# The transform along h with the table as weights instead of the images

### What is the reference?

```
x = group_norm(x)                              # (4, 64, 256, 256), 32 groups
xf = rfft2(instance_norm(x), norm='forward')   # only rows -32..31, columns 0..31 are used
q, k, v = (spectral_conv(xf, w) for w in ...)  # 8 x 8 low frequencies
att = softmax(q k^T) v                         # between the 64 images of a batch
att = instance_norm(att) + x
mix = irfft2(xf(instance_norm(att)) * mix_w)   # 32 x 32 frequencies, back to 256 x 256
out = x + (instance_norm(instance_norm(mix + skip * instance_norm(att))) + att)
```

### Which lines change?

The transform along h now has the table as weights and moves the images. A quad's matmul takes a piece of 32 table columns (32 sines, or 32 cosines) as weights and moves 256 columns of an image; four such pieces (two images of a pair, sine and cosine) write four quarters of the 128 partitions of one PSUM bank. The result has frequencies on the partitions and w along the row, so it is copied to a buffer YS, turned by four 128 x 128 transposes for each quad (`turn_rows`), and copied once more into Y. The copy to YS is ScalarE's, but in the first batch it is DVE's.

The 65th row (cosine 32) has no place in the four quarters. `edge` gathers it in the bank psY[1] over the whole batch: its weights are 32 columns that are zero but for one, another one for each quad, so that each quad adds its images to rows of their own. At the batch's end `turn_edge` turns the rows, and `keep_edge` copies them to Y before and after.

As psY[1] is held the whole batch, the second part of the coefficients (`late_part`) moves to psT[1], its work on DVE (`second_part`) to the start of the next step, and its waits on TensorE to other places. QT moves into an unused part of Y. In Y the order of the 65 numbers changes, and the readers' indices with it. The diff is cut to its core.

```diff
-    fwd = np.zeros((128, HC, 128))
+    fwd = np.zeros((128, HC, 2, NV))
+    edge = np.zeros((128, HC, QUADS + NV - 1))
     for a in range(HC):
         h = 2 * p + a
-        fwd[:, a, 0:NV + 1] = np.cos(ang(h, np.arange(NV + 1)))
-        fwd[:, a, NV + 1:SHARE] = np.sin(ang(h, np.arange(1, NV + 1)))
+        fwd[:, a, 0], fwd[:, a, 1] = np.sin(ang(h, np.arange(1, NV + 1))), np.cos(ang(h, np.arange(NV)))
+        edge[:, a, QUADS - 1] = np.cos(2 * np.pi * ((NV * h) % 256) / 256)
...
+        def row_bank(nb, k):
+            if nb == 0:
+                return (psY[0], psP[0])[k % 2]
+            return psP[0] if k == QUADS - 1 else psY[0]
...
-            def forward(nb, p):
-
-                if not (isinstance(nb, int) and nb == 0 and p < 2):
-                    pe.wait_ge(y_kept, 32 * nb + p - 1)
-                for i in range(2):
-                    pe.wait_ge(loaded(2 * p + i), 16 * nb + 16)
-                    for c in range(WC):
-                        for a in range(HC):
-                            last = mm(psY[p % 2][:, (2 * i + c) * 128:(2 * i + c + 1) * 128],
-                                      image(nb, 2 * p + i)[:, a, c * 128:(c + 1) * 128], FWD[:, a, :],
-                                      start=a == 0, stop=a == HC - 1)
+            def forward(nb, k):
+
+                if nb == 0 and k > 1:
+                    pe.wait_ge(y_kept, k - 1)
+                if nb and k:
+                    if k == QUADS - 1:
+                        pe.wait_ge(out_made, 64 * nb - 2)
+                    else:
+                        pe.wait_ge(y_kept, QUADS * nb + k)
+                for n in range(4 * k, 4 * k + 4):
+                    pe.wait_ge(loaded(n), 16 * nb + 16)
+                for g in range(2):
+                    for a in range(HC):
+                        for t in range(2):
+                            x = image(nb, place(4 * k + 2 * g + t))
+                            for s in range(2):
+                                r0 = 64 * t + NV * s
+                                last = mm(row_bank(nb, k)[r0:r0 + NV, W * g:W * (g + 1)], FWD[:, a, NV * s:NV * (s + 1)],
+                                          x[:, a, :], start=a == 0, stop=a == HC - 1)
+                last.then_inc(rows_made, 1)
+
+            def turn_rows(nb, k):
+
+                if nb:
+                    pe.wait_ge(rows_kept, QUADS * (nb - 1) + k + 1)
+                else:
+                    pe.wait_ge(rows_first, k + 1)
+                for c in range(WC):
+                    for g in range(2):
+                        last = nc.tensor.transpose(row_bank(nb, k)[:, W * c + 128 * g:W * c + 128 * (g + 1)],
+                                                   YS[:, g, 128 * c:128 * (c + 1)], UNIT[:, :])
                 last.then_inc(y_made, 1)
 
+            def edge(nb, k):
+
+                for a in range(HC):
+                    for t in range(4):
+                        last = mm(psY[1][NV * t:NV * (t + 1), 0:W], EDGE[:, a, QUADS - 1 - k:QUADS - 1 - k + NV],
+                                  image(nb, place(4 * k + t))[:, a, :],
+                                  start=k == 0 and a == 0, stop=k == QUADS - 1 and a == HC - 1)
+                if k == QUADS - 1:
+                    last.then_inc(edge_made, 1)
+
+            def turn_edge(nb):
+
+                pe.wait_ge(edge_kept, nb + 1)
+                for c in range(WC):
+                    last = nc.tensor.transpose(psY[1][:, W + 128 * c:W + 128 * (c + 1)],
+                                               YS[:, 0, 128 * c:128 * (c + 1)], UNIT[:, :])
+                last.then_inc(edge_turned, 1)
...
                 pe.wait_ge(scaled_w, 4 * b + 4)
                 for c in range(WC):
                     last = mm(psZ[1][0:64, 0:IMGS], GWR[:, c, 0, :, :].rearrange("p r v -> p (r v)"),
-                              Y[:, c, :, 0], start=c == 0, stop=c == WC - 1)
+                              Y[:, c, :, NV], start=c == 0, stop=c == WC - 1)
                 last.then_inc(z_raw, 1)
+                pe.wait_ge(edge_in_y, b + 1)
                 raw_modes(b, 0, (0,))
...
             def produce(b, more):
-                for u in range(QUADS + (LAG if more else 0)):
-                    new = more and u >= LAG
+                for u in range(QUADS):
+                    k = u - LAG
+                    new = more and k >= 0
                     if new:
-                        if u == LAG:
+                        if k == 0:
                             pe.wait_ge(mode_weighted, 8 * b + 8)
-                        forward(b + 1, 2 * (u - LAG))
-                        if u == second(b) + 1:
+                        else:
+                            edge(b + 1, k - 1)
+                        forward(b + 1, k)
+                    inverse_w(b, 2 * u)
+                    if u + 1 < QUADS:
+                        if more and u == second(b) + 1:
                             pe.wait_ge(var_made, 2 * b + 2)
-                        if u == second(b) + 4:
+                        if more and u == second(b) + 4:
                             pe.wait_ge(c2_kept, 2 * b + 2)
-                        if u == second(b) + 5:
+                        if more and u == second(b) + 5:
                             pe.wait_ge(d_added, 6 * b + 6)
-                        forward(b + 1, 2 * (u - LAG) + 1)
-                    if new and u > LAG:
-                        add_squares(b + 1, u - LAG - 1)
-                    if u < QUADS:
-                        inverse_w(b, 2 * u)
-                        if u + 1 < QUADS:
-                            inverse_h(b, u + 1)
-                        if new and u in (second(b), second(b) + 3, second(b) + 4):
-                            pe.wait_ge(y_kept, 32 * (b + 1) + 2 * (u - LAG) + 2)
+                        inverse_h(b, u + 1)
+                    if not more:
+                        late_part(b, u)
+                    inverse_w(b, 2 * u + 1)
+                    if new:
+                        turn_rows(b + 1, k)
+                        if k:
+                            add_squares(b + 1, k - 1)
+                    if more:
                         if u == second(b):
-                            energy(b, 1)
-                        if u == second(b) + 3:
-                            spread(b, 1)
-                        if u == second(b) + 4:
-                            turn_low(b, 1)
-                        inverse_w(b, 2 * u + 1)
+                            pe.wait_ge(t_kept, 32 * b + 2 * u + 4)
+                        late_part(b, u)
                 if more:
-                    add_squares(b + 1, QUADS - 1)
+                    forward(b + 1, QUADS - 2)
+                    edge(b + 1, QUADS - 3)
+                    forward(b + 1, QUADS - 1)
+                    turn_rows(b + 1, QUADS - 2)
+                    edge(b + 1, QUADS - 2)
+                    edge(b + 1, QUADS - 1)
+                    turn_rows(b + 1, QUADS - 1)
+                    for k in range(QUADS - 3, QUADS):
+                        add_squares(b + 1, k)
+                    turn_edge(b + 1)
...
             pe.wait_ge(setup_vec, 1)
             for n in range(6):
                 mm(psZ[0][:, 0:128], ONES[:, :], ONES[:, :], start=True, stop=True)
-            pe.wait_ge(fwd_in, 16)
+            pe.wait_ge(fwd_in, 48)
             for k in range(QUADS):
-                forward(0, 2 * k)
-                forward(0, 2 * k + 1)
                 if k:
-                    add_squares(0, k - 1)
+                    edge(0, k - 1)
+                forward(0, k)
+                if k:
+                    turn_rows(0, k - 1)
+                if k > 1:
+                    add_squares(0, k - 2)
+            edge(0, QUADS - 1)
+            turn_rows(0, QUADS - 1)
             pe.wait_ge(tables_in, 16 * TABLES)
+            add_squares(0, QUADS - 2)
             add_squares(0, QUADS - 1)
+            turn_edge(0)
...
-            def keep_y(nb, p):
-                act.wait_ge(y_made, 32 * nb + p + 1)
-                i0 = place(2 * p)
-                nc.scalar.activation(Y[:, :, i0:i0 + 3:2, :].rearrange("p c i u -> p i c u"),
-                                     psY[p % 2][:, :].rearrange("p (i c u) -> p i c u", i=2, c=WC)[:, :, :, 0:SHARE], ACT.Copy)\
+            def keep_rows(nb, k):
+                act.wait_ge(rows_made, QUADS * nb + k + 1)
+                nc.scalar.activation(YS[:, :, :], row_bank(nb, k)[:, :].rearrange("p (g w) -> p g w", g=2), ACT.Copy)\
+                    .then_inc(rows_kept, 1)
+
+            def keep_y(nb, k):
+                act.wait_ge(y_made, QUADS * nb + k + 1)
+                nc.scalar.activation(Y[:, :, 4 * k:4 * k + 4, 0:2 * NV],
+                                     row_bank(nb, k)[:, :].rearrange("p (c i u) -> p c i u", c=WC, i=4), ACT.Copy)\
                     .then_inc(y_kept, 1)
+
+            def keep_edge(nb):
+                act.wait_ge(edge_made, nb + 1)
```

(134 more changed lines are left out.)

### What did one profiled run look like?

One profiled execution on the slowest core, in us unless ns is written; L12 is line 12 of the kernel. 1 busy time (PEld: TensorE's weight loads), 2 busy tenths in 40 slices (PEclk: granted clock), 3 DMA queues, 4 the chain that ended last, 5 costly groups with the idle time before them and its releaser, 6 DMA issues. The chain is left out here.

```text
span 617.3 us, 14108 instructions
## 1 busy us (share of the span) xinstructions
PE 578.8 (94%) x5360; PEld 497.1 (81%) x5360; DVE 475.4 (77%) x976; ACT 344.3 (56%) x792; POOL 314.9 (51%) x291
## 2 busy tenths in 40 slices
PE   9999997999999999899999999889999999977985
PEld 9999766889998966789899876679999996655864
DVE  4666787878777779778777688787877778877886
ACT  5777455566665534665566535466556653553441
POOL 0270036939762003993975002595785400489992
PEclk9999999999999999899999999999999999997999
DMA  8997000889999900299899850069999970014687
GB/s 323 335 385 264 1 2 2 269 289 328 342 317 310 316 15 1 79 334 333 295 321 305 315 206 1 2 232 311 293 326 325 297 266 0 3 62 172 252 312 295
DMA packets 72354, 136.34 MB, mean 221 GB/s; under 512 B 5920, under 2 KB 6560, under 8 KB 72288
## 3 DMA queue, kind: packets, MB, share of 16 engines
q1 hardware_dynamic: 72288, 135.44, 64.3%
HBM read 68.32 MB, written 67.11 MB: 219 GB/s over the span
## 5 line engine op out<-in xcount | busy, mean ns | idle before, releaser
L881 POOL TENSOR_TENSOR X<-X,ALPHA 128x1024 f32<-128x1024 f32 (+1 forms) x131 | 233.3, 1812 | 49.2 <-DVE IM L1178 33.7
L388 PEld LDWEIGHTS psY<-FWD,X 128*128 128x128 f32 x2048 | 234.9, 193 | 15.0 <-issue 14.9
L388 PE MATMUL psY<-FWD,X 128*128 128x128 f32 x2048 | 246.1, 279 | 0.0
L946 DVE TENSOR_TENSOR X<-X,psO 128x1024 f32<-128x1024 f32 (+1 forms) x140 | 155.7, 1128 | 64.5 <-PE psO L454 61.4
L982 DVE TENSOR_REDUCE QP<-SQ 128x32 f32<-128x512 f32 x256 | 162.1, 679 | 36.0 <-ACT SQ L613 35.5
L454 PE MATMUL psO<-INVW,T 64*128 64x256 f32 x1024 | 142.5, 400 | 18.6 <-DVE X L946 15.0
L613 ACT ACTIVATE SQ<-X 128x512 f32<-128x512 f32 x256 | 146.4, 622 | 4.0 <-DMA X<-in_x 2.1
L454 PEld LDWEIGHTS psO<-INVW,T 64*128 64x128 f32 x1024 | 97.2, 191 | 35.1 <-issue 13.7
L641 ACT ACTIVATE T<-psT,BIA,SCL 128x256 f32<-128x256 f32 x128 | 65.2, 559 | 105.4 <-PE psT L439 100.0
L860 POOL TENSOR_TENSOR POW<-POW,OMEGA 128x256 f32<-128x256 f32 x32 | 23.2, 737 | 168.8 <-ACT POW L623 168.8
L605 ACT ACTIVATE Y<-psY 128x260 f32<-128x260 f32 x128 | 49.8, 389 | 65.8 <-PE psY L388 65.5
(11 more groups left out here) (206 smaller groups left out, 460.0 us busy)
## 6 DMA issues: line engine op xcount, KB each, us to landing
X<-in_x SPq DMA_DIRECT2D x116, 512.0 KB, 5.5
out<-X SPq DMA_DIRECT2D x116, 512.0 KB, 5.3
X<-in_x SPq DMA_DIRECT2D x24, 256.0 KB, 4.5
out<-X SPq DMA_DIRECT2D x24, 256.0 KB, 2.3
INVH<-t_inv_h SPq DMA_DIRECT2D x1, 256.0 KB, 9.3
LW<-in_low_w SPq DMA_DIRECT2D x1, 204.0 KB, 6.3
GWT<-t_w SPq DMA_DIRECT2D x1, 192.0 KB, 10.0
FWD<-t_fwd SPq DMA_DIRECT2D x1, 128.0 KB, 2.0
```

What stands on the lines that cost most here:

```text
L388: last = mm(psY[p % 2][:, (2 * i + c) * 128:(2 * i + c + 1) * 128], image(nb, 2 * p + i)[:, a, c * 128:(c + 1) * 128], FWD[:, a, :], start ...
L881: P.tensor_tensor(v, v, al, MUL).then_inc(x_scaled, n)
L946: return V.tensor_tensor(out, a, b, op)
```

### How long did it take before?

| | |
|---|---|
| time, median of 3 | 620.66 us (620.26 to 620.79) |
| profiled execution | 619.44 us, its span 617.3 us |
| TensorE matmul busy | 578.8 us, 94% of the span |
| TensorE weight load busy | 497.1 us, 81% |
| DVE busy | 475.4 us, 77% |
| ScalarE busy | 344.3 us, 56% |
| GpSimd busy | 314.9 us, 51% |
| matmuls of `forward`, with the image as weights | 2048 records, 246.1 us busy |
| matmuls of `inverse_w` and `inverse_h` | 1024 and 512 records, 142.5 and 68.9 us busy |
| ScalarE's copy of `forward`'s result | 128 of 0.389 us, 49.8 us busy |
| DMA | 136.34 MB, 221 GB/s over the span |

### What did the forecast say?

TensorE was taken to bound the kernel wherever the change acts. About 0.38 us saved on each of 64 quads, 24 us at most, less 10 us taken back, gave 607 us, range 596 to 624.

### Faster or slower?

Change in run time: +0.87%.

The kernel became slower: 625.55 us, median of 5 (623.52 to 636.39), beside 620.66 us for the kernel before in the same rounds. The ratio is 1.0087, with a 95% interval of 1.0065 to 1.0108. The profiled execution took 623.52 us, its span 621.7 us.

The account below looks back on a forecast made before the run.

Parts of the forecast that it names:

- 24 us saved on 64 quads: Whole kernel: about 0.38 us saved per quad over 64 quads, 24 us at most.
- The quad: Per quad on TensorE: transform, edge rows, transposes and array-form change together 3.3 us against 3.68.
- four quarters of the array work side by side: In a quad's transform and edge rows: 56 ns a record, so 48 records cost 2.7 us.
- The 0.1 us: In each quad on TensorE: 0.1 us added for one more change of array form.
- The rival, 75 ns a record: Four quarters don't overlap fully: a quad needs 4.2 us, 0.5 more; kernel near 650 us; chance of slower 0.20.
- The DMA floor: Shared stage: 2.1 MB per quad takes 6.0 us at 349 GB/s, so about 6.3 us reachable and little less.
- The moved waits: In each batch: moved waits for the second half of the coefficients add 1 or 2 us.
- the 10 us taken back: Whole kernel: 10 us deducted from the gain for DMA, extra copies, batch ends and coefficient waits.
- the longer chain at each batch's end: At each batch's end: copy, transpose, copy and the gathered row; no size of its own given.
- The first stage: First stage: a quad is the same transform and little else, near 3.8 us, with the same 0.38 us saving.
- DVE's copy: First stage: one DVE copy per quad, with enough room as DVE was busy 35.61 us in 58.

### Why was the prediction wrong?

The forecast was 607 us, from 24 us saved on 64 quads less 10 us, and the kernel took 625.55 us in place of 620.66. The loops saved the 24 us, but the stretches behind them took 23.4 us of it back, and a lower clock 4.6 us more in the attends. A quad is four images; the shared stage is the loop in which TensorE does the synthesis of one batch and the transform of the next.

**The quad was right.** The prediction put a quad's transform, edge rows and transposes at 3.3 us in place of 3.68, from the guess that four quarters of the array work side by side as well as two halves. They do: a record of 256 columns with 32 weight columns took 57.5 ns, where two halves took 113 ns a record; four 128 x 128 transposes took 0.49 us. With the edge rows the parts add up to 3.22 us. The 0.1 us that the prediction added for one more change of array form was an estimate without a row, and no run shows it by itself. The quad of the shared stage went from 6.68 to 6.23 us. The Trainium skill, "TensorEngine Tiling (Array Packing)", section Theoretical Speedup, gives up to 4x for a dimension of 32 or less. The traces agree: records of 256 columns that use the whole array follow each other at 216 ns, 3.8 times the 57.5. The rival, 75 ns a record, did not happen.

**The DMA floor was no floor in the loop.** The prediction feared that 2.1 MB per quad would keep the quad from going under some 6.3 us. It came to 6.23 with TensorE busy without a gap, and with 26 of 64 image loads of each of batches 1 to 3 left out the loops took the same 94.3 us.

**The moved waits cost nothing.** The prediction gave the waits for the second half of the coefficients 1 or 2 us a batch. The loop over the 16 quads of a synthesis, with 14 quads of the next batch's transform in it, fell from 102.5 to 94.3 us, by 8.2 us. Fourteen quads at 0.45 us make 6.3, and one set of edge rows of 0.89 us falls behind the loop; the gain is more than these 7.2 us. And in the first loop TensorE waited the same 2.5 us, at its start, before and after the change.

**The step that failed was the 10 us taken back for all that stands outside the quad, with the longer chain at each batch's end in it.** The three tails, from the last `inverse_w` of a batch to the next attend, grew from 9.4 us to 15.6, 19.1 and 16.7: 23.4 us, nearly all of the 24.6 us that the loops won. That is the main cause: the end of a batch alone cost more than twice the 10 us. It has these parts, which overlap and so do not add up:

- The order of TensorE's work. The change put the addition of quad 13's squares behind the last transposes. DVE's buffer holds two quads' sums, so DVE could do quad 15's sums only after that addition. And the last transform, whose images come last, stood ahead of quad 14's transposes, so that TensorE waited for images with work at hand, and ScalarE waited 3.23 us for the transposes before it could square quad 15. DVE stood idle 5.42 us for both reasons, only about the last 1.9 of them for the place in its buffer, and TensorE then waited 2.43 us for DVE in each batch, where it had waited 0.57 in the first tail before the change. With the additions alone moved forward the kernel took 620.98 us (ratio to the kernel before 0.9999, against 1.0087); with quad 14's transposes and edge rows moved ahead as well, 612.72 us (0.9884). So the order alone is worth 2.0%, about 12.6 us: in the profile 9.6 us in the tails and 3.9 in the attends, whose clock fell less. The main idea of the change, kept whole, makes the kernel 1.2% faster, and that time lies within the range of 596 to 624 us.
- Late images. The loop reaches its end 8.2 us sooner, but each image goes into a place that a store must free, and the DMA engines are near full until the last images are there (share 1.00 from 200 to 214 us, and no less from 498 to 506 us); the waits were 1.51 us in the first tail, 0.94 and 2.68 in the second, 2.86 in the third. With 26 of 64 loads of each batch left out these waits vanish and the kernel takes 615.16 us (ratio 0.9918). This is where the DMA limit that the prediction looked for in the quad did bite.
- The lower clock, as told below, about 3.4 us.
- A longer chain that the better order leaves. With it and no image wait, the first tail is still 12.11 us, 2.7 more than before: transform, copy, transposes, copy, and the edge rows.

**The clock was not in the sum at all.** Ahead of the second attend TensorE was busy 2.94, 2.44 and 2.79 us of three windows of 4 us, and then the granted clock was 0.50, the lower of its two levels (1.2 of 2.4 GHz), from 214 us to about 221 us. Three attends took 1.1 to 1.9 us longer each, 4.6 us in all. The tails lost by it too: the last transform of the second one took 3.23 us instead of 1.86, and from the last addition of squares to the attend the three took 1.90, 2.47 and 1.62 us where the better order, at the full clock, took 1.33. That is 3.4 us of the 23.4, so the clock cost 8.0 us in all. Filling the last wait of each tail with five unused matmuls brought those attends back to 36.26 us, and the kernel to a ratio of 1.0040; with the better order two of the three came back without any filler (36.26, 36.25, 37.15 us). The Trainium skill, "TensorE: Matmul & The Clock Gate", section What's actually happening, says that an idle TensorE falls back to half of its clock and a busy one gets it back. The windows here agree in direction, but TensorE was not idle in them: it was busy for more than half of each, and its longest wait was 2.43 us.

**The first stage gained little.** The prediction counted its 16 quads in the 24 us. Its period did fall, from 3.80 to 3.43 us, 5.9 us over 16 quads. But the first transform now needs four images and three tables where one image and one table did, and starts at 8.46 us instead of 3.82, and its first 32 records took 3.39 us instead of 1.84. (In the kernel before, the first 64 records lost 1.3 us in the same way.) At the end a wait of 0.97 us for DVE's copy comes on top, to which the prediction gave room enough and no time. The stage came out 1.4 us longer. The late start and the wait were not tried alone.

What stays open: how much of the image waits is left with the better order in a typical run (one profile showed 0, 2.38 and 2.75 us), what the better order and earlier images would give together, and whether the first 32 records were slow by the clock, as their spacing suggests (see the last section).

### What carries over to other kernels?

When a change makes a loop shorter, read the stretch behind the loop with the same care: whatever ran there off TensorE's path (loads, sums, copies) has that much less time, and a gain can come back as waits. In such a tail put each piece of an in-order engine's work as soon as its input exists, and what waits for the last load behind everything that doesn't; here that order decided between 0.9% slower and 1.2% faster. Idle time of a few microseconds on TensorE should be priced together with the lower clock of the stage that follows.

### What was not expected of the hardware?

- Four 32-column pieces of float32 weights, with one image moving past two of them and another past the other two, ran fully side by side: 32 records of 256 columns in 1.84 us, 57.5 ns each, with no visible cost of the many small weight loads (weight load busy fell from 497.1 to 393.3 us).
- A float32 transpose of 128 x 128 shows as one record, not two, and took 0.49 us for four, 123 ns each, about as much as one of the two records of a 128-column matmul (115 ns).
- The first 32 records after a 4.49 us wait at the kernel's start took 3.39 us instead of 1.84, nearly twice as long, although the granted clock is recorded as 1.00 there. With the additions of squares moved alone, the same 32 records took 3.46 us in a tail where the granted clock was 0.53. And the very first matmuls, of 128 columns, follow each other at 213 ns in both kernels, where 115 is usual. So the spacing is that of the lower clock, which the profile does not show there:

```profile
8.46 3.64 PE L414 MATMUL psY<-X,FWD 128*32 128x256 f32 x32 [4.49 <-DMA X<-in_x]
11.85 1.41 PE L434 MATMUL psY<-X,EDGE 128*32 128x256 f32 x16
13.07 1.92 PE L414 MATMUL psO<-X,FWD 128*32 128x256 f32 x32
```

- The changed kernel's times spread more (623.52 to 629.41 us in four of five runs) than those of the kernel before (620.26 to 621.22), and the mean granted clock of the execution is lower in the longer ones: 0.974 at 623.52 us, 0.957 at 629.41 us.
